# A decoder layer on one core: guards and stores moved from SyncE's queue to ScalarE's, and the links between two attention stages reordered

## The chip, the cores and the metric

The kernel runs on one core of one Trainium2 chip. The metric is the time of one execution on the device, in microseconds (us); the median of three runs is given, and a profiled execution beside it. The engines are TensorE (PE; its weight loads are PEld), VectorE (DVE), ScalarE (ACT), GpSimd (POOL) and SyncE (SP). In this kernel SP does nothing but wait for semaphores and issue DMAs. Each engine works through its own instructions in the order in which they are written, and waits on semaphores for the others.

## The reference

A post-norm decoder layer on x of shape (4, 1024, 256), with a context of 77 rows per batch entry:

```python
x = _layernorm(x + _L0_attn_ref(x, ...))          # causal self-attention, 16 heads of 16, 4 key heads
x = _layernorm(x + _L0_xattn_ref(x, ctx_1024, ...))  # cross-attention over the 77 context rows, 16 heads of 16
x = _layernorm(x + _L0_ffn_ref(x, ...))           # 256 -> 1024 -> 256, inputs and weights rounded to 8-bit steps

def _quant_per_tensor(x):
    scale = jnp.maximum(jnp.max(jnp.abs(x)), MIN_RANGE) / QP
    return (_ste_round(x / scale), scale)
```

Each of the two softmaxes subtracts a row's largest score. The kernel finds that maximum with a pass of its own on TensorE and VectorE, ahead of the scores that are exponentiated.

## The kernel before, in words

There are four parts: projections for the self-attention (`project`), self-attention, cross-attention (both in `attend`), and the feed-forward part (`ffn`). The change lies in `attend` alone, and nearly all of it between the end of the self-attention and the end of the cross-attention.

The sequence is cut into eight halves of 512 rows (`N = 8`), and the sixteen heads into four groups of four (`NG = 4`). Self-attention runs over 16 groups (batch entry, head group), each with 12 units of score, exp and value work. In the last two groups, the work on the first halves for the cross-attention is slipped in between the units (`first_halves(k)`, k from 0 to 23).

Cross-attention is a software pipeline: a loop over i from 0 to N + 2 (a **round**) and over g from 0 to 3 (a **step**, m = 4i + g). "Step (1, 2)" means i = 1, g = 2. In step m the engines do this for different halves at once:

- PE: `scores(m, 0)` and `scores(m, 1)`, `values(m-1)`, the transpose of the row maxima of step m + 2 (`turn`), the matmuls for the maxima of step m + 3 (`maxima`), and, by g, one of: query projection of half i + 2 (`project_q`), output projection of half i - 2 (`project_out("o_g")`), transposes, output projection of the self-attention for half i + 4 (`project_out("o_f")`).
- ACT: `exps(m, 0)`, `take_u(m-1)` (copies the weighted values with their sums out of PSUM into `u_sb`), `exps(m, 1)`, and by g the query's parts, normalisations and copies. `scores(m, 1)` may start only when `exps(m, 0)` is through, and `scores(m+1, 0)` only when `exps(m, 1)` is.
- DVE: `split(m+2)` writes the row maxima as two bf16 rows, the **guard**; then the maxima of step m + 3, residual additions, statistics, and the third part of the query.
- SP, in this order in every step: `store_u(m-1)` (waits for ACT's `take_u(m-1)`; one DMA of the sums into `sums`, one of the values to DRAM as `u_cross`), `load_guard(m+2)` (waits for DVE's `guard_done`; two DMAs from `guard` into rows of `q_aug`), and then by g the large transfers: queries to DRAM and back (`store_parts`, `load_q`, which waits for the landing of `store_parts`), the values and inverse sums of self- and cross-attention (`load_f_u`, `load_f_inv`, `store_inv`, `load_g_u`, `load_g_inv`), and `store_x2`.

`scores(m, 0)` waits for the guard of step m (`guard_in`), `maxima(m+3)` for its queries (`q_in`), `take_u(m)` for the landing of the store of step m - 2 (`u_sb` has two buffers).

The stretch between the last self-attention unit and `scores(0, 0)` is called the **link** here. PE has in it the maxima of steps 0 to 2, two transposes of half 2, `project_out("o_f", 3)` and then, before the round loop,

```python
pe.wait_ge(s["wo_g_in"], 16)
```

a wait for the cross-attention's output weights. PE's and ACT's banks in PSUM (`w_ps`, two) are given out by an ordered list (`banks`): the query projection of half 2 takes the bank that `project_out("o_f", 3)` filled, when DVE's `add_residual("f", 3)` has emptied it. The feed-forward weights (`w[0]` and `w[1]`, 1 MB each) are loaded in the link too, DVE takes their largest values (`w_largest`), POOL spreads them over the partitions, DVE makes the scale, ACT rounds the weights (two activations of 2048 columns) and DVE turns them into integers.

## Time and profile before

| | |
|---|---|
| median of 3 runs | 994.51 us (991.8 to 995.18) |
| the profiled execution's own time | 994.8 us |
| its span on the core | 993.1 us |
| busy: PE / DVE / ACT / POOL | 835.4 / 714.8 / 598.6 / 249.3 us |
| last self-attention matmul to the first `scores` | 601.64 to 629.89 us of the span |
| rounds 0 to 7 | 629.89 to 849.20 us |
| feed-forward part | 883.1 to 993.1 us |

Times "at 629.9" are microseconds from the span's start. A wait in the profile is the idle time of an engine before an instruction, with what ended it. The duration of an SP row (SPq) is that of issuing the DMA, not of the transfer. TensorE's clock has two levels, 1.2 and 2.4 GHz; the granted clock of a stretch is given as a share of the full one.

### The profile page before, as it was taken

Reading aid. Unit: us, or ns where it says so; the run is one execution under the profiler, and the core shown is the slowest. Engines: PE = TensorE matmul, PEld = TensorE weight load, DVE = VectorE, ACT = ScalarE, POOL = GpSimd, SP = SyncE. Lnnn points to the kernel's source line nnn. Section 1 sums busy time; section 2 is a strip of 40 time slices with the busy share of each in tenths; the row PEclk is TensorE's granted clock in tenths of the full one; section 3 lists DMA queues with packets and bytes.
Section 4 is the critical chain, followed back from the end, with each engine's and each line's share of the span. In section 5 each row is a group of like instructions: output and inputs, shape, how many; then the busy total and the mean of one; then the engine's idle time right before and its main releaser. Section 6 shows DMA issues by size and latency. Waiting matters only on the chain. (4 is left out here: it accounts for less than half of the span.)

```text
span 993.1 us, 17879 instructions
## 1 busy us (share of the span) xinstructions
PE 835.4 (84%) x5356; PEld 362.3 (36%) x5356; DVE 714.8 (72%) x2004; ACT 598.6 (60%) x844; POOL 249.3 (25%) x285
## 2 busy tenths in 40 slices
PE   7878579999899989999999897397899878469585
PEld 4534123333333333333333435144455434232253
DVE  3879949888688978888889414454767456259797
ACT  2623246676577656666766683185676647249885
POOL 2000021222122221122211453031332211218076
PEclk9968569999899999999999997587999869679799
DMA  7664343212222111222213227546767774312022
GB/s 234 191 194 146 117 124 99 80 52 68 75 83 84 50 51 65 89 68 68 67 44 102 60 89 163 160 130 186 194 194 199 195 194 146 127 43 85 1 75 96
DMA packets 84040, 111.45 MB, mean 112 GB/s; under 512 B 26981, under 2 KB 57962, under 8 KB 80874
## 3 DMA queue, kind: packets, MB, share of 16 engines
q1 hardware_dynamic: 83946, 110.27, 37.2%
q8 instruction: 50, 0.82, 0.3%
q14 instruction: 44, 0.36, 0.1%
HBM read 66.51 MB, written 42.94 MB: 110 GB/s over the span
## 5 line engine op out<-in xcount | busy, mean ns | idle before, releaser
L1234 ACT ACTIVATE tl_probs<-tl_scores_ps 128x1024 f32<-128x1024 f32 (+3 forms) x384 | 294.3, 813 | 161.3 <-PE tl_scores_ps L1055 160.5
L669 DVE CUSTOM_DVE_ANT_0 sa_unused<-sa_mx_ps,sa_mask 128x512 bf16<-128x512 f32 (+3 forms) x512 | 222.1, 486 | 36.9 <-PE sa_mx_ps L652 32.2
L652 PE MATMUL sa_mx_ps<-sa_k_aug,sa_q_aug 96*128 96x512 bf16 (+3 forms) x768 | 218.3, 346 | 21.2 <-DVE sa_part_max L669 11.7
L1055 PE MATMUL tl_scores_ps<-sa_q_aug,sa_k_aug 98*128 98x512 bf16 (+3 forms) x768 | 185.9, 333 | 22.8 <-DVE sa_guard L693 6.6
L673 DVE TENSOR_REDUCE sa_part_max<-sa_mx_ps 128x1 f32<-128x512 f32 x256 | 165.0, 683 | 28.0 <-PE sa_mx_ps L652 25.9
L1070 PE MATMUL tl_u_ps<-tl_probs,sa_v_aug 128*32 128x512 f32 (+3 forms) x1536 | 166.5, 506 | 1.6 <-POOL tl_probs L1429 1.5
L1429 POOL TENSOR_SCALAR_AFFINE_SELECT tl_probs<-tl_probs 128x512 f32<-128x512 f32 x128 | 81.4, 637 | 341.3 <-ACT tl_probs L1234 341.0
L652 PEld LDWEIGHTS sa_mx_ps<-sa_k_aug,sa_q_aug 96*128 96x128 bf16 x768 | 70.7, 99 | 176.3 <-DVE sa_part_max L669 104.9
L1287 ACT ACTIVATE tl_probs<-tl_scores_ps 77x1024 f32<-77x1024 f32 x64 | 65.0, 1015 | 68.2 <-PE tl_scores_ps L1133 68.0
L1055 PEld LDWEIGHTS tl_scores_ps<-sa_q_aug,sa_k_aug 98*128 98x128 bf16 x768 | 64.5, 99 | 97.9 <-ACT tl_probs L1234 37.6
L1133 PE MATMUL tl_scores_ps<-sa_q_aug,tl_k_aug 98*77 98x512 bf16 x128 | 44.3, 431 | 24.6 <-ACT tl_probs L1287 9.0
L1492 DVE TENSOR_TENSOR residual<-sa_mx_ps,residual 128x512 f32<-128x512 f32 x32 | 21.9, 690 | 57.6 <-PE sa_mx_ps L1091 57.6
L1524 DVE TENSOR_REDUCE tl_row_max<-tl_scores_ps 128x4 f32<-128x308 f32 x128 | 54.5, 465 | 11.4 <-PE tl_scores_ps L1117 11.2
L1070 PEld LDWEIGHTS tl_u_ps<-tl_probs,sa_v_aug 128*32 128x32 f32 x1536 | 30.6, 109 | 60.3 <-issue 40.3
L1091 PE MATMUL sa_mx_ps<-tl_wo_g,sa_k_aug 128*128 128x256 f32 x128 | 39.6, 467 | 12.1 <-POOL sa_k_aug L1393 12.1
L1117 PE MATMUL tl_scores_ps<-tl_k_aug,sa_q_aug 96*128 96x77 bf16 x512 | 35.1, 218 | 14.9 <-DVE tl_row_max L1524 7.5
L1723 PE MATMUL ff_ps<-wq_int,ff_hq 128*128 128x256 bf16 x256 | 36.6, 285 | 10.8 <-DVE ff_hq L1845 7.6
L1739 ACT ACTIVATE ff_h_all<-ff_ps,ff_b1s,ff_s 128x512 f32<-128x512 f32 x64 | 43.3, 955 | 3.1 <-PE ff_ps L1708 3.0
L365 ACT ACTIVATE pj_parts<-pj_rot 128x1024 bf16<-128x1024 f32 x8 | 8.5, 1057 | 60.5 <-DVE pj_rot L430 60.5
L286 PE MATMUL pj_q_ps<-pj_xT,pj_wq 128*128 128x512 f32 x64 | 36.0, 714 | 10.7 <-ACT pj_ab L341 5.4
L669 DVE DVE_READ_ACCUMULATOR2_ANT sa_part_max<- 128x1 f32 x512 | 41.8, 82 | 0.0
L1834 DVE TENSOR_REDUCE ff_hmax<-ff_h_all 128x1 f32<-128x1024 f32 (+1 forms) x33 | 39.0, 1187 | 3.9 <-ACT ff_h_all L1739 0.4
(153 smaller groups left out, 1054.4 us busy)
## 6 DMA issues: line engine op xcount, KB each, us to landing
u_self<-tl_u_sb SPq DMA_DIRECT2D x32, 256.0 KB, 2.5
u_cross<-tl_u_sb SPq DMA_DIRECT2D x32, 256.0 KB, 5.1
q_parts<-pj_parts SPq DMA_DIRECT2D x8, 768.0 KB, 3.8
sa_q_aug<-q_parts SPq DMA_DIRECT2D x16, 384.0 KB
xq_parts<-tl_parts SPq DMA_DIRECT2D x8, 768.0 KB, 6.6
sa_q_aug<-xq_parts SPq DMA_DIRECT2D x16, 384.0 KB, 5.2
pj_xT<-in_xT SPq DMA_DIRECT2D x8, 512.0 KB, 5.3
sa_q_aug<-q_parts SPq DMA_DIRECT2D x16, 256.0 KB
```

The lines of the kernel that those rows point to most:

```text
L652: mm = pe.matmul(self.mx_ps[:, f % NMAX, at:at + w], self.q_aug[0:ROWS, g, h, c * P:(c + 1) * P], self.k_aug[0:ROWS, g, k0:k0 + w], start= ...
L669: last = nc.vector.tensor_tensor_reduce(self.unused[:, f % self.NMAX, at:at + w], scores_in, self.mask[:, TH - w:TH], 1.0, -3.0e38, ALU.ad ...
L673: last = nc.vector.tensor_reduce(self.part_max[:, h, col:col + 1], scores_in, AX_X, ALU.max)
L1055: mm = pe.matmul(scores_ps[:, x, y, 0:w], k_self[0:ROWS + 2, g, kb * P:(kb + 1) * P], q_self[0:ROWS + 2, g, 2 * x + y, half * TH + q0:half ...
L1070: mm = pe.matmul(u_ps[32 * h:32 * h + VW, q0:q0 + w], v_self[:, g, kb, :], probs[:, u % NBUF, h, 0:w], start=(u in (0, NT)), stop=(u in (N ...
L1091: mm = pe.matmul(o_ps[:, k % 2 * D:(k % 2 + 1) * D], attn[:, n % 2, c, k * P:(k + 1) * P], wo[:, c, :], start=(c == 0), stop=(c == KC - 1))
L1133: mm = pe.matmul(st_ps[0:CT, y, :], k_aug[0:ROWS + 2, g, 2 * x + y, n // 2, :], q_aug[0:ROWS + 2, n % 2, g, 2 * x + y, :], start=True, sto ...
L1234: nc.scalar.activation(probs[:, u % NBUF, 2 * x:2 * x + 2, 0:w], scores_ps[:, x, :, 0:w], ACT.Exp, scale=QK_SCALE).then_inc(self_exp, 1)
L1287: nc.scalar.activation(probs[0:CT, m % 2, 2 * x:2 * x + 2, :], st_ps[0:CT, :, :], ACT.Exp, scale=QK_SCALE).then_inc(s["exp_done"], 1)
L1429: pool.affine_select(out=block_probs, in_=block_probs, compare_op=ALU.is_ge, fill=0.0, base=0, pattern=[[0, HG], [1, P]], channel_multipli ...
L1524: nc.vector.tensor_reduce(row_max[:, m % 2, :, c], mx_ps[:, c % 2, :, 0:CT], AX_X, ALU.max).then_inc(s["max_taken"], 1)
L1739: nc.scalar.activation(h_all[:, n, h, :], ps[:, h, :], ACT.Gelu, bias=b1s[:, h:h + 1], scale=s1[:, 0:1]).then_inc(gelu_done, 1)
```

## The change

Four edits, all of them in the order of instructions; no arithmetic is added or taken away.

1. `store_u(m-1)` and `load_guard(m+2)` for m + 2 of 2 and above leave SP's steps. ACT issues them, as the last things of its step m, guards first. The guards of steps 0 and 1 stay on SP.
2. The loads of the cross-attention's output weights go from the link to the start of the attention; the loads of the feed-forward weights go to step (0, 1), their largest values to the ends of steps (1, 0) and (1, 1), POOL's part to (1, 2), the scale to (1, 3), ACT's rounding from the end of (0, 3) to the end of (2, 0), DVE's integers to (2, 1) and (2, 3).
3. In SP's last self-attention group and link: `load_f_u(3)` and `load_f_inv(3)` come ahead of the queries' loads, `store_self` is no longer behind `store_parts(1)`, the guards of steps 0 and 1 stand between the queries' loads and no longer behind the sums.
4. DVE's `third_part(1)` comes after the first four maxima; POOL multiplies the values of half 3 (`normalise_f(3)`) inside the last self-attention group.

```diff
 # SP, last group (after == 0) and link
-                    store_parts(0)
-                    for a in range(2):
-                        load_q(0, a)
                     load_f_u(3)
+                    store_parts(0)
                     load_f_inv(3)
-                    store_parts(1)
-                    load_q(1, 0)
+                    for a in range(2):
+                        load_q(0, a)
                 store_self(b, g, 1)
 
             run_groups(sp, group)
+            store_parts(1)
+            load_guard(0)
+            load_q(1, 0)
+            load_guard(1)
             load_q(1, 1)
-            for side in range(2):
-                sp.wait_ge(self_stored[side], ALL_STORED)
-            for n in range(6, N):
-                load_f_sums(n)
-            load_guard(0)
-            load_guard(1)
...
 # SP, steps
-                    if step(m - 1):
-                        store_u(m - 1)
-                    if step(m + 2):
-                        load_guard(m + 2)
...
 # ACT
+            def store_u(m):
+                n, g = divmod(m, NG)
+                act.wait_ge(s["u_taken"], m + 1)
+                need(act, s["recip_done"], n - 1)
+                nc.scalar.dma_start(sums[32 * g:32 * g + 32, n % 2, :], u_sb[HD:P:VW, m % 2, :].rearrange(
+                    "h (j t) -> h j t", j=8)).then_inc(sums_in[m % 2], 16)
+                nc.scalar.dma_start(u_cross[n, g], u_sb[:, m % 2, :]).then_inc(u_stored[m % 2], 16)
+
+            def load_guard(m):
+                act.wait_ge(s["guard_done"], m + 1)
+                for k in range(2):
+                    nc.scalar.dma_start(q_aug[ROWS + k:ROWS + k + 1, m // NG % 2, m % NG].rearrange(
+                        "s h (c t) -> s (h c) t", t=P), guard[:, m % 2, k, :]).then_inc(guard_in[m % 2], 16)
...
+                    if step(m + 2):
+                        load_guard(m + 2)
+                    if step(m - 1):
+                        store_u(m - 1)
-                    if i == 0 and g == 3:
+                    if i == 2 and g == 0:
                         act.wait_ge(s["w_inverted"], 1)
...
 # DVE
-            invert_self_sums(6, N)
-            for k in range(2):
-                dve.wait_ge(s[f"w_in{k}"], 16)
-                nc.vector.tensor_reduce(w_largest[:, k:k + 1], w[k], AX_X, ALU.max,
-                                        apply_absolute_value=True).then_inc(s["w_max"], 1)
...
+                    if i == 1 and g < 2:
+                        dve.wait_ge(s[f"w_in{g}"], 16)
+                        nc.vector.tensor_reduce(w_largest[:, g:g + 1], w[g], AX_X, ALU.max,
+                                                apply_absolute_value=True).then_inc(s["w_max"], 1)
```

How the instructions stand on the engines before and after is shown at three places. The first is SP's queue in the link, before the change. `xq_parts<-tl_parts` is the store of half 1's queries, `sa_q_aug<-xq_parts` their loads, `u_self` the last values of the self-attention, `sa_q_aug<-tl_guard` the guards.

```order
L860 DMA xq_parts<-tl_parts 128x6x512
L871 DMA sa_q_aug<-xq_parts 48x1x4096
L871 DMA sa_q_aug<-xq_parts 32x1x4096
L871 DMA sa_q_aug<-xq_parts 16x4096
L923 DMA u_self<-tl_u_sb 128x512
...
L841 DMA tl_sums_f<-u_self 128x1x64 x2
L887 DMA sa_q_aug<-tl_guard 1x16x128 x4
L1003 DMA tl_wo_g<-in_xwo 128x2x256
L1006 DMA x2T_kept<-in_w1T 128x2x1024
```

The same place on SP after the change.

```order
L915 DMA u_self<-tl_u_sb 128x512
L860 DMA xq_parts<-tl_parts 128x6x512
L887 DMA sa_q_aug<-tl_guard 1x16x128 x2
L871 DMA sa_q_aug<-xq_parts 48x1x4096
L871 DMA sa_q_aug<-xq_parts 32x1x4096
L871 DMA sa_q_aug<-xq_parts 16x4096
L887 DMA sa_q_aug<-tl_guard 1x16x128 x2
```

The guard of step 0 now follows the store of the queries directly, that of step 1 follows the first load of half 1's queries, and the output weights and the feed-forward weights are no longer here.

The second place is ACT at the ends of steps (3, 0) and (3, 1), before the change. `tl_q` is the query, `tl_parts` its bf16 parts, `tl_probs` the exponentials, `tl_u_sb` the values taken.

```order
L1270 ACTIVATE tl_q<-sa_mx_ps,tl_q_bias 128x512
L1276 ACTIVATE tl_parts<-tl_q 128x1024
L1287 ACTIVATE tl_probs<-tl_scores_ps 77x1024
L1296 ACTIVATE tl_u_sb<-tl_u_ps 128x512
L1287 ACTIVATE tl_probs<-tl_scores_ps 77x1024
L1280 ACTIVATE tl_parts<-tl_q 128x1024
L1249 ACTIVATE residual<-residual,tl_ln_f 128x256 x4
L1287 ACTIVATE tl_probs<-tl_scores_ps 77x1024
```

The same place on ACT after the change.

```order
L1259 ACTIVATE tl_q<-sa_mx_ps,tl_q_bias 128x512
L1265 ACTIVATE tl_parts<-tl_q 128x1024
L1290 DMA sa_q_aug<-tl_guard 1x16x128 x2
L1283 DMA tl_sums<-tl_u_sb 32x1x64
L1285 DMA u_cross<-tl_u_sb 128x512
L1276 ACTIVATE tl_probs<-tl_scores_ps 77x1024
L1299 ACTIVATE tl_u_sb<-tl_u_ps 128x512
L1276 ACTIVATE tl_probs<-tl_scores_ps 77x1024
L1269 ACTIVATE tl_parts<-tl_q 128x1024
L1238 ACTIVATE residual<-residual,tl_ln_f 128x256 x4
L1290 DMA sa_q_aug<-tl_guard 1x16x128 x2
```

Four DMAs now stand between the last activation of a step and the first exponential of the next.

The third place is DVE in the link, before the change: `tl_q` and `tl_parts` for half 1, residual and statistics of half 2, the maxima.

```order
L1514 TENSOR_TENSOR tl_q<-tl_q,tl_parts 128x1024
L1519 TENSOR_TENSOR tl_parts<-tl_q,tl_parts 128x1024
L1492 TENSOR_TENSOR residual<-sa_mx_ps,residual 128x512 x2
L1499 BN_STATS tl_stats_f<-residual 128x6 x4
L1504 BN_AGGR tl_mv_f<-tl_stats_f 128x2 x4
L1507 TENSOR_SCALAR tl_ln_f<-tl_mv_f 128x4
L1509 TENSOR_SCALAR tl_ln_f<-tl_mv_f 128x4
L1524 TENSOR_REDUCE tl_row_max<-tl_scores_ps 128x4 x8
```

The same place on DVE after the change.

```order
L1522 TENSOR_TENSOR tl_q<-tl_q,tl_parts 128x1024
L1500 TENSOR_TENSOR residual<-sa_mx_ps,residual 128x512 x2
L1507 BN_STATS tl_stats_f<-residual 128x6 x4
L1512 BN_AGGR tl_mv_f<-tl_stats_f 128x2 x4
L1515 TENSOR_SCALAR tl_ln_f<-tl_mv_f 128x4
L1517 TENSOR_SCALAR tl_ln_f<-tl_mv_f 128x4
L1532 TENSOR_REDUCE tl_row_max<-tl_scores_ps 128x4 x4
L1527 TENSOR_TENSOR tl_parts<-tl_q,tl_parts 128x1024
```

The third part of half 1's query moved behind the residual, the statistics and four of the maxima.

## Rows read from the trace of the kernel before

**Rows 1.** Windows, two stretches: busy us (count) by engine, granted clock, DMA share, GB/s

```profile
601.64:629.89 28.25, 13.00 (x78) 9.62 (x74) 11.10 (x30) 3.87 (x7) 8.17 (x5) 0.65 0.67 161
...
667.60:849.20 181.60, 152.49 (x1003) 81.13 (x1003) 107.19 (x288) 114.91 (x163) 45.55 (x34) 0.87 0.67 187
```

**Rows 2.** Waits from 601.6 to 639.2: total us, times, longest us

```profile
PE tl_scores_ps L1133 <- DMA tl_wo_g<-in_xwo: 8.9, 1, 8.9
...
PE sa_mx_ps L1106 <- DVE residual L1492: 7.5, 1, 7.5
```

**Rows 3.** Timeline of the link: start us, us, engine, line [idle before <-releaser]

```profile
601.41 1.23 DVE L1519 TENSOR_TENSOR tl_parts<-tl_q,tl_parts 128x1024 bf16<-128x1024 f32 x1 [3.77 <-ACT tl_parts L1280]
...
602.67 0.40 SPq L860 DMA_DIRECT2D xq_parts<-tl_parts  x1
...
614.53 6.46 PE L1091 MATMUL sa_mx_ps<-tl_wo_f,tl_un_f 128*128 128x256 f32 x16 [0.89 <-POOL tl_un_f L1388]
615.16 1.86 SPq L871 DMA_DIRECT2D sa_q_aug<-xq_parts  x3
...
624.34 2.49 SPq L887 DMA_DIRECT2D sa_q_aug<-tl_guard  x4
626.88 0.59 SPq L1003 DMA_DIRECT2D tl_wo_g<-in_xwo  x1
...
629.90 1.07 PE L1133 MATMUL tl_scores_ps<-sa_q_aug,tl_k_aug 98*77 98x512 bf16 x2 [8.91 <-DMA tl_wo_g<-in_xwo]
...
636.17 2.29 DVE L1567 TENSOR_REDUCE tl_w_largest<-tl_probs 128x1 f32<-128x2048 f32 x1 [1.25 <-DMA tl_probs<-in_w2T]
...
639.20 3.75 PE L1106 MATMUL sa_mx_ps<-tl_xnT,tl_wq_in_order 128*128 128x512 f32 x4 [7.49 <-DVE residual L1492]
```

**Rows 4.** Waits from 667.6 to 849.2, rounds 1 to 7

```profile
PE tl_scores_ps L1133 <- ACT tl_probs L1287: 7.1, 15, 1.0
PE tl_scores_ps L1117 <- DMA sa_q_aug<-xq_parts: 7.0, 3, 3.3
PE tl_scores_ps L1133 <- DMA sa_q_aug<-tl_guard: 6.7, 2, 4.3
```

**Rows 5.** Timeline of round 1, around one late guard

```profile
674.00 1.21 SPq L856 DMA_DIRECT2D tl_inv_f<-inv_self  x2
...
676.36 1.20 SPq L887 DMA_DIRECT2D sa_q_aug<-tl_guard  x2
...
685.22 2.34 POOL L1388 TENSOR_TENSOR tl_un_f<-tl_un_f,tl_inv_f 128x1024 f32<-128x1024 f32 x1 [13.97 <-DMA tl_inv_f<-inv_self]
...
686.24 1.07 PE L1133 MATMUL tl_scores_ps<-sa_q_aug,tl_k_aug 98*77 98x512 bf16 x2 [4.31 <-DMA sa_q_aug<-tl_guard]
```

**Rows 6.** Lines 894, 896, 887: issue ns min/median/max, first and last start; landing

```profile
L894 SPq DMA_DIRECT2D tl_sums<-tl_u_sb x32: 566/578/607, 649.3 to 848.4; - x32
...
L896 SPq DMA_DIRECT2D u_cross<-tl_u_sb x32: 440/450/1463, 649.9 to 849.0; - x32
...
DMA to landing us min/median/max: 2.1/5.1/9.9
...
L887 SPq DMA_DIRECT2D sa_q_aug<-tl_guard x64: 503/589/1639, 624.3 to 836.7; - x64
...
DMA to landing us min/median/max: 1.7/2.7/9.2
```

**Rows 7.** Windows of rounds 1 and 3

```profile
667.60:698.00 30.40, 23.96 (x147) 12.43 (x148) 14.61 (x38) 17.15 (x24) 8.80 (x5) 0.78 0.63 169
...
727.60:752.80 25.20, 23.84 (x174) 14.11 (x173) 18.86 (x54) 18.81 (x28) 7.54 (x7) 1.00 0.68 200
```

**Rows 8.** ACT's timeline in round 3, around two step ends

```profile
732.32 1.06 ACT L1276 ACTIVATE tl_parts<-tl_q 128x1024 bf16<-128x1024 f32 x1
...
738.21 2.06 ACT L1249 ACTIVATE residual<-residual,tl_ln_f 128x256 f32<-128x256 f32 x4
740.17 1.00 ACT L1287 ACTIVATE tl_probs<-tl_scores_ps 77x1024 f32<-77x1024 f32 x1
```

More of the change, by code:

```diff
@@ L888, in load_guard @@
                         "s h (c t) -> s (h c) t", t=P), guard[:, m % 2, k, :]).then_inc(guard_in[m % 2], 16)
-            def store_u(m):
-                n, g = divmod(m, NG)
-                sp.wait_ge(s["u_taken"], m + 1)
-                need(sp, s["recip_done"], n - 1)
-                sp.dma_start(sums[32 * g:32 * g + 32, n % 2, :], u_sb[HD:P:VW, m % 2, :].rearrange(
-                    "h (j t) -> h j t", j=8)).then_inc(sums_in[m % 2], 16)
-                sp.dma_start(u_cross[n, g], u_sb[:, m % 2, :]).then_inc(u_stored[m % 2], 16)
             def store_inv(n):
@@ L984, in group @@
                 if after == 0:
+                    load_f_u(3)
                     store_parts(0)
+                    load_f_inv(3)
                     for a in range(2):
                         load_q(0, a)
[L988 to L991 removed]
                 store_self(b, g, 1)
             run_groups(sp, group)
+            store_parts(1)
+            load_guard(0)
+            load_q(1, 0)
+            load_guard(1)
             load_q(1, 1)
[L996 to L1010 removed]
             for i in range(N + 3):
@@ L1014, in _ @@
                     m = i * NG + g
-                    if step(m - 1):
-                        store_u(m - 1)
-                    if step(m + 2):
-                        load_guard(m + 2)
+                    if i == 0 and g == 0:
+                        for side in range(2):
+                            sp.wait_ge(self_stored[side], ALL_STORED)
+                        for n in range(6, N):
+                            load_f_sums(n)
+                    if i == 0 and g == 1:
+                        for k, name, chunks in ((0, "w1T", KC), (1, "w2T", HC)):
+                            sp.dma_start(w[k].rearrange("p (c n) -> p c n", c=chunks),
+                                         io[name].rearrange("(c p) n -> p c n", p=P)).then_inc(s[f"w_in{k}"], 16)
+                    if i == 1 and g == 0:
+                        sp.wait_ge(s["recip_f"], 3)
+                        for n in range(6, N):
+                            store_f_inv(n)
                     if g == 0:
@@ L1420, in first_halves @@
                     bias(0)
+                if k == 22:
+                    normalise_f(3)
             def group(b, g, after):
@@ L1442, in _ @@
             bias(1)
-            normalise_f(3)
             for i in range(N + 3):
@@ L1447, in _ @@
                         bias(i + 2)
-                    if g == 1 and i == 0:
+                    if g == 2 and i == 1:
                         pool.wait_ge(s["w_max"], 2)
@@ L1552, in _ @@
             invert_self_sums(2, 6)
-            for n in range(2):
-                rest(n)
-                third_part(n)
+            rest(0)
+            third_part(0)
+            rest(1)
             for a in range(2):
@@ L1561, in _ @@
                     maxima(m, c)
+                if m == 0:
+                    third_part(1)
                 if m >= 1:
                     split(m - 1)
-            invert_self_sums(6, N)
-            for k in range(2):
-                dve.wait_ge(s[f"w_in{k}"], 16)
-                nc.vector.tensor_reduce(w_largest[:, k:k + 1], w[k], AX_X, ALU.max,
-                                        apply_absolute_value=True).then_inc(s["w_max"], 1)
             for a in range(2):
@@ L1598, in _ @@
                                 largest(i - 3)
-                    if i == 0 and g == 2:
+                    if i == 0 and g == 1:
+                        invert_self_sums(6, N)
+                    if i == 1 and g < 2:
+                        dve.wait_ge(s[f"w_in{g}"], 16)
+                        nc.vector.tensor_reduce(w_largest[:, g:g + 1], w[g], AX_X, ALU.max,
+                                                apply_absolute_value=True).then_inc(s["w_max"], 1)
+                    if i == 1 and g == 3:
                         dve.wait_ge(s["w_all_max"], 1)
@@ L1603, in _ @@
                         nc.vector.reciprocal(w_inv[:, :], weights["scale"][:, 0:2]).then_inc(s["w_inverted"], 1)
-                    if i in (1, 2) and g == 0:
-                        k = i - 1
+                    if i == 2 and g in (1, 3):
+                        k = g // 2
                         dve.wait_ge(s["w_round"], k + 1)
```

12 lines of the change are left out of this document (1 added, 11 removed).

## Prediction

> **What bounds the kernel now.** I read the windows first, to see which stretches are not full. In the rounds of the cross-attention PE is busy 152.5 of 181.6 us, ACT 114.9 and DVE 107.2, at a granted clock of 0.87. In the link PE is busy 13.0 of 28.3 us, at 0.65 [rows 1]. So the link is half empty, and in the rounds PE leads and ACT is second.
>
> Then the waits of the link, for what ended them. PE stands 8.9 us before the first scores, put down to the load of the output weights, and 7.5 us before the query projection of half 2, put down to DVE's residual [rows 2]. The timeline says what was late. PE finishes `project_out("o_f", 3)` at 614.53 + 6.46 = 620.99. SP had issued the store of half 1's queries at 602.67, could issue their load only when it had landed, at 615.16, and came to the guards of steps 0 and 1 at 624.34 and to the output weights at 626.88; the first scores run at 629.90 [rows 3]. Guards and weights are late by their place in SP's queue. The second wait is DVE's: it stands for the feed-forward weights and reduces them (the second until 636.17 + 2.29 = 638.46) before the residual that frees the bank PE wants; PE goes on at 639.20 [rows 3].
>
> In rounds 1 to 7 PE waits 6.7 us for guards, 7.0 us for queries, 7.1 us for ACT's exponentials [rows 4]. The largest guard wait is no matter of issue: that guard was issued at 676.36, behind the inverse sums issued at 674.00, and both arrived together: POOL starts on those at 685.22, PE on its scores at 686.24 [rows 5]. Guards take 2.7 us to land at the median and 9.2 at most [rows 6]: they stand behind large transfers of SP's own queue.
>
> **The change, part by part.** I make the sum against the profiled execution's own 994.8 us (span 993.1); the median of the runs is 994.5, so 0.3 us apart.
>
> (a) The output weights are loaded long before, and the guards no longer stand behind the sums. PE's 8.9 us [rows 2] go if guard 0 is in `q_aug` when PE is through with `project_out("o_f", 3)`. `third_part(1)` now comes behind residual, statistics and four maxima, so the store of half 1's queries starts about 4 us later than 602.67; SP then issues guard 0 as soon as `split(0)` is done, at about 609. It stands behind that store, whose own landing took 12.5 us (602.67 to 615.16, [rows 3]) with six query loads ahead of it, and has a clearer queue now. 609 plus 2.7 to 9.2 [rows 6] gives 612 to 618, against 618 to 621 for PE: -8.9, at worst nothing of it lost.
>
> (b) DVE's third part waited 3.77 us for ACT at 601.41, and PE waited 0.89 us for POOL before `project_out("o_f", 3)` [rows 3]. With that wait out of DVE's way and POOL's product made earlier, the chain to PE's last projection starts sooner: between 0 and 4.7 us. The residual it does first needs PE's previous projection, which ends less than 2 us ahead of 601.41; I take -2.
>
> (c) The bank wait: -7.5 [rows 2]. DVE's two reductions of 2.29 us each [rows 3] come back at the ends of steps (1, 0) and (1, 1), where DVE is busy 14.6 of 30.4 us [rows 7]: cover enough; 0 to +4.6, I take +1. If that cover were gone they would cost the 4.6.
>
> (d) 2 MB of weights now load in step (0, 1) beside transfers that PE needs. Bounds: 0, and the whole 7.0 us that PE waits for queries in rounds 1 to 7 once more [rows 4]. Half 2's queries are not stored for another step and a half: +2. ACT's rounding moves from (0, 3) to (2, 0) with its length: 0 in the sum.
>
> (e) SP no longer waits for ACT in each step, and guards and value stores leave its queue. Guard waits: -6 of the 6.7 [rows 4]; least 0. Queries: their store, landing and load are a chain of their own: 0 (bound -7.0).
>
> At this place the Trainium skill speaks against the change: "DMA: Bandwidth & Descriptors", section "Issuing engines are not separate DMA queues", says that transfers issued by different engines run on the same 16 DMA engines and interleave, so that issuing from several saves the sequencer's time only. By that, term (e) would be 0 and the sum 6 us higher. The same page's "Queues, rings and completion order" says that SP and ACT each own a ring on each DMA engine, served in turn, which would let a guard pass a backlog. No row here shows ACT's ring.
>
> (f) The clock. Round 1 took 30.4 us at 0.78, round 3 25.2 us at 1.00 with more done [rows 7]. The low clock follows the link's idle stretches (0.65, [rows 1]). Less idling should bring it back sooner: between 0 and 10 us over rounds 0 to 2, beside the waits already counted; -3.
>
> (g) What ACT pays. Per step it issues the sums (0.58), the values (0.45) and two guards (0.59 each): 2.21 us; 32 steps make 70.7 us [rows 6]. This is the open price; no row of before shows a DMA on ACT. Low end 0, if its sequencer issues while the engine computes; high end 70.7, if it does not and all lies on the path. What the rows show: in round 3 ACT's activations run nose to tail at step ends, 2.06 us of normalising and then the exponential at once, 1.06 us of the query's first part and again at once [rows 8]. If issue overlaps what is already queued, the two ends with four normalisations leave 0.15 us each, the end with the first part 1.15, the end with two copies about 1.1: 2.6 us per round, 20 over eight. Behind the DMAs stand `exps(m+1, 0)`, and for it PE's `scores(m+1, 1)`. PE has maxima and a projection to do meanwhile, and ACT idles 66.7 of 181.6 us [rows 1], so I put half on the path: +10.
>
> The Trainium skill, "Advanced Engine Details and Errata", section "Sequencer and Instruction Queues", says that the sequencer pushes compute instructions into a queue and runs others itself, and that further instructions are read and queued while it does; with its queue depth of 8 for ScalarE the sequencer could run a whole step end ahead. By that, (g) is nearer 0 than 10. No run here shows it.
>
> Sum: -8.9 - 2 - 7.5 + 1 + 2 - 6 - 3 + 10 = -14.4, so 994.8 - 14.4 = 980.4. I say 980. The feed-forward part is not touched.
>
> **What is queued behind ACT's new waits.** `load_guard(m+2)` waits for DVE's `split(m+2)`, begun at DVE's step m; ACT's exponential of the next step stands behind it. `take_u(m)` waits for the landing of the values of step m - 2, now issued a step later. Steps are 6.3 us in round 3 (25.2 / 4, [rows 7]), landing is 5.1 at the median and 9.9 at most [rows 6], so a store has just about time. If it has not, that adds to (g).
>
> **The rivals.**
>
> *ACT's issue is free* (0.15): (g) 0 and the clock back more fully, (f) -6: 994.8 - 27.4 = 967. For it: ACT's idle is larger than the 2.21 us issued in a step (66.7 us over 29 steps is 2.3). Against: the step ends of [rows 8] have no idle.
>
> *Slower: ACT issues only between activations* (0.15). Place: every step end of the rounds. Of the 70.7 us half falls into idle, as in (g): +35 in place of +10, so 980.4 + 25 = 1005. It decides from the point where (g) passes 24.4 us, 0.76 us per step on the path. For it: ACT would hold 18.8 + 4 x 2.21 = 27.7 us of work in round 3, against its 25.2 [rows 7]. Against: in rounds 5 to 7 ACT has little to do.
>
> *A new wait in the link* (0.12). Guard 1 is now behind the first load of half 1's queries, and so behind the landing of a store that starts later. If that again takes 12.5 us [rows 3], from about 606 to 619, guard 1 is issued at 621 and lands at 624 to 630, while PE wants it about 6 us after 618. Up to 6 us, and more on the clock: +8, 988.
>
> *Guards land no sooner* (0.06): term (e) 0, 986.
>
> **How the numbers follow.** My case has 0.52. Its own range is 973 to 988: (g) between 4 and 18. The range for 8 in 10 takes in the free issue and the two delays and stops short of the slower rival's centre: 966 to 997. A measurement of this kernel can tell about 0.3%, 3 us, from no change. Faster (under 991.5): 0.50 of my case, 0.15 free issue, 0.09 and 0.05 of the two delays: 0.79. Slower (over 997.5): 0.14 of the rival. Same: the rest, 0.07.
>
> **What would show it.** In the changed profile the first scores at 616 to 620 in place of 629.9, and no wait of PE for the output weights or the residual: (a) to (c). Waits for guards under 1 us, and their landing never near 9: (e). A clock above 0.8 in rounds 0 and 1: (f). ACT's gap between the last activation of a step and `exps(m+1, 0)` under 1.2 us where PE is not late: (g); gaps of 2.2 us at every end would be the slower rival. The prediction is wrong if rounds 3 and 4, at full clock before, come out more than 2 us longer each, or if PE stands in the link for guard 1 or for ACT waiting on DVE's guard or on the landing of its own stores.

## The result, and the profile after

The changed kernel takes 987.29 us at the median of 20 runs (981.7 to 993.11), the kernel before, run beside it, 993.15 (20 runs, 986.36 to 999.37). The ratio is 0.9942, 95% interval 0.9923 to 0.9961: faster by 0.58%, some 5.8 us, where 14.4 were forecast. The sign is right and the time lies in the range; the size is less than half.

The profiled execution of after took 993.11 us (span 991.4), at the slow end of its runs, and it is already 2.45 us behind the profile of before ahead of the link (a store of the self-attention's values is issued at 583.99, before at 581.54). So I compare lengths of stretches, not times from the start.

The link first, as a timeline (start us, us, engine, line, and in brackets the idle time before it); it answers to [rows 3]:

```profile
609.71 0.38 SPq L860 DMA_DIRECT2D xq_parts<-tl_parts  x1
...
612.00 1.17 SPq L887 DMA_DIRECT2D sa_q_aug<-tl_guard  x2
613.41 1.82 SPq L871 DMA_DIRECT2D sa_q_aug<-xq_parts  x3
...
615.09 5.46 PE L1080 MATMUL sa_mx_ps<-tl_wo_f,tl_un_f 128*128 128x256 f32 x16
615.27 1.16 SPq L887 DMA_DIRECT2D sa_q_aug<-tl_guard  x2
...
620.38 0.60 PE L1122 MATMUL tl_scores_ps<-sa_q_aug,tl_k_aug 98*77 98x512 bf16 x2
...
621.21 1.10 PE L1095 MATMUL sa_mx_ps<-tl_xnT,tl_wq_in_order 128*128 128x512 f32 x2
```

`project_out("o_f", 3)` ends at 615.09 + 5.46 = 620.55 and the first scores stand right at its end, at 620.38 (the ends of matmuls are modelled); the query projection of half 2 follows at 621.21. Before it was 629.90 and 639.20. Both waits of [rows 2] are gone. The guard of step 0 is issued at 612.00, 2.3 us behind the store of the queries.

What the link gave, the rounds took back. Counted from the first exponential of one round to the first of the next, in us (round 7 to its last exponential):

| round | 0 | 1 | 2 | 3 | 4 | 5 | 6 | 7 | sum |
|---|---|---|---|---|---|---|---|---|---|
| before | 35.4 | 29.0 | 30.1 | 25.1 | 24.6 | 27.5 | 26.8 | 14.8 | 213.3 |
| after | 28.9 | 34.0 | 31.7 | 29.7 | 26.3 | 26.2 | 25.6 | 19.3 | 221.6 |

Windows of the link, of round 1 and of round 3 (us, then busy us and count of PE, PEld, DVE, ACT, POOL, granted clock, DMA share, GB/s), against [rows 1, 7]:

```profile
604.09:620.38 16.29, 11.50 (x78) 8.75 (x75) 10.12 (x25) 3.87 (x7) 5.86 (x4) 0.69 0.68 157
650.20:684.20 34.00, 26.03 (x152) 13.10 (x152) 20.89 (x42) 16.46 (x22) 3.93 (x4) 0.70 0.67 178
715.90:745.60 29.70, 25.32 (x180) 15.23 (x172) 20.63 (x53) 19.30 (x29) 10.16 (x8) 0.94 0.72 190
```

The link took 16.3 us in place of 28.2. Round 3, which ran at 1.00, now has 0.94, and PE idles 4.4 us in it against 1.4. PE's waits in the rounds (total us, times, longest), against [rows 4]:

```profile
PE tl_scores_ps L1122 <- ACT tl_probs L1276: 22.9, 21, 4.6
PE tl_scores_ps L1122 <- DMA sa_q_aug<-tl_guard: 8.0, 3, 5.7
```

PE waited 7.1 us for exponentials in rounds 1 to 7 before (9.0 with round 0); now 22.9 in rounds 0 to 7. The waits for queries are nearly gone (7.0 before, under 1 now), and a guard of round 0 costs 5.7. ACT's own timeline shows where the exponentials lose their time. Two step ends of round 3, with the DMAs that ACT issues (ACTq), against [rows 8]:

```profile
722.09 1.06 ACT L1265 ACTIVATE tl_parts<-tl_q 128x1024 bf16<-128x1024 f32 x1
722.10 1.59 ACTq L1290 DMA_DIRECT2D sa_q_aug<-tl_guard  x2
723.79 0.60 ACTq L1283 DMA_DIRECT2D tl_sums<-tl_u_sb  x1
724.42 0.46 ACTq L1285 DMA_DIRECT2D u_cross<-tl_u_sb  x1
724.99 1.02 ACT L1276 ACTIVATE tl_probs<-tl_scores_ps 77x1024 f32<-77x1024 f32 x1 [1.84 <-issue]
...
742.77 1.02 ACT L1276 ACTIVATE tl_probs<-tl_scores_ps 77x1024 f32<-77x1024 f32 x1 [0.29 <-PE tl_scores_ps L1122]
742.91 1.29 ACTq L1290 DMA_DIRECT2D sa_q_aug<-tl_guard  x2
743.69 1.08 ACT L1238 ACTIVATE residual<-residual,tl_ln_g 128x256 f32<-128x256 f32 x2
...
744.95 0.46 ACTq L1285 DMA_DIRECT2D u_cross<-tl_u_sb  x1
745.17 0.59 ACT L1238 ACTIVATE residual<-residual,tl_ln_g 128x256 f32<-128x256 f32 x1
745.66 1.01 ACT L1276 ACTIVATE tl_probs<-tl_scores_ps 77x1024 f32<-77x1024 f32 x1
```

At the first end the DMAs start with the activation that stands ahead of them and take 2.78 us; the activation covers 1.06, and the next exponential comes 1.84 us late. At the second, four normalisations are queued, the DMAs run under them, and nothing is lost. The "exposed" time below is this: what an unbroken run of DMA rows in ACT's timeline reaches beyond the end of the last activation that started ahead of it, summed over the steps. In after it is 40.2 us, 5.0 a round. It is an upper bound, since an activation that starts while such a DMA is being issued isn't counted as cover: time in which ACT issues and no activation runs at all is 31.9 us in after.

Two more rows of after: the landing of ACT's guards, and DVE's wait for the sums, which SP used to issue in time (no such wait before).

```profile
L1290 ACTq DMA_DIRECT2D sa_q_aug<-tl_guard x60: 511/602/1301, 626.5 to 835.3; - x60
...
DMA to landing us min/median/max: 1.6/3.8/9.1
```

```profile
DVE tl_recip L1548 <- DMA tl_sums<-tl_u_sb: 12.0, 5, 5.5
...
ACT tl_parts L1269 <- DVE tl_q L1522: 9.0, 2, 5.8
```

One thing more changed, on SP. The feed-forward weights stand in SP's step (0, 1), but with stores and guards gone nothing in SP's steps (0, 0) and (0, 1) waits for the rounds any more. In after SP issues them at 622.28, 1.9 us behind the first scores; in kernel 2 below, where SP has stores and guards again, at 634.42, 10.9 us behind them. They take 17.1 and 20.6 us to land in place of 5.6 and 8.1, and the late guard of round 0 falls into that time: written at 627.94, issued at 630.06, waited for until 636.25.

```profile
622.28 0.46 SPq L1002 DMA_DIRECT2D x2T_kept<-in_w1T  x1
...
630.06 1.15 ACTq L1290 DMA_DIRECT2D sa_q_aug<-tl_guard  x2
...
636.25 1.07 PE L1122 MATMUL tl_scores_ps<-sa_q_aug,tl_k_aug 98*77 98x512 bf16 x2 [5.73 <-DMA sa_q_aug<-tl_guard]
```

So four theories were open for the lost time: the **issuing** that is exposed on ACT (C), the **sums** that reach DVE late (D), the **guards** that are late or slow on ACT's queue (E, F), and, as the outsider, the **clock and the weights' loads** in the rounds (B). A fifth, SP running ahead into round 0, has no experiment of its own.

### The profile page after: what moved, and what is told of

The parts are those of the page before. It is cut to its first block and busy times, and to the rows that moved or that the text cites. A ratio compares the mean times of both kernels' runs of the same rounds, so it can differ in the third digit from the quotient of the medians.

```text
span 991.4 us, 17879 instructions
## 1 busy us (share of the span) xinstructions
PE 840.0 (85%) x5356; PEld 363.3 (37%) x5356; DVE 720.0 (73%) x2004; ACT 599.5 (60%) x844; POOL 246.7 (25%) x285
## 5 line engine op out<-in xcount | busy, mean ns | idle before, releaser
L673 DVE TENSOR_REDUCE sa_part_max<-sa_mx_ps 128x1 f32<-128x512 f32 x256 | 164.9, 682 | 28.2 <-PE sa_mx_ps L652 26.1
L1122 PE MATMUL tl_scores_ps<-sa_q_aug,tl_k_aug 98*77 98x512 bf16 x128 | 46.9, 454 | 31.2 <-ACT tl_probs L1276 22.9
L1059 PEld LDWEIGHTS tl_u_ps<-tl_probs,sa_v_aug 128*32 128x32 f32 x1536 | 30.6, 109 | 60.7 <-issue 40.3
L1080 PE MATMUL sa_mx_ps<-tl_wo_g,sa_k_aug 128*128 128x256 f32 x128 | 41.9, 488 | 10.9 <-POOL sa_k_aug L1400 10.9
L286 PE MATMUL pj_q_ps<-pj_xT,pj_wq 128*128 128x512 f32 x64 | 35.9, 713 | 10.9 <-DMA pj_xT<-in_xT 5.5
L1133 PE MATMUL tl_u_ps<-tl_probs,xv 77*32 77x512 f32 x256 | 41.9, 733 | 1.3 <-ACT tl_probs L1276 1.3
L1539 DVE CAST tl_guard<-sa_mx_ps 16x128 bf16<-16x128 f32 x32 | 8.8, 276 | 45.1 <-PE sa_mx_ps L1113 45.0
```

Source lines behind the costliest of these rows:

```text
L673: last = nc.vector.tensor_reduce(self.part_max[:, h, col:col + 1], scores_in, AX_X, ALU.max)
L1059: mm = pe.matmul(u_ps[32 * h:32 * h + VW, q0:q0 + w], v_self[:, g, kb, :], probs[:, u % NBUF, h, 0:w], start=(u in (0, NT)), stop=(u in (N ...
L1122: mm = pe.matmul(st_ps[0:CT, y, :], k_aug[0:ROWS + 2, g, 2 * x + y, n // 2, :], q_aug[0:ROWS + 2, n % 2, g, 2 * x + y, :], start=True, sto ...
```

## The experiments

Each kernel was timed against the kernel before on the same chip. The last column turns its ratio into us at 994.5.

| kernel | DMAs ACT issues per step | exposed us | PE waits for guards, us | ratio (95% interval) | us |
|---|---|---|---|---|---|
| changed | 4 | 40.2 | 8.0 | 0.9942 (0.9923 to 0.9961) | -5.8 |
| 1: edit 1 alone | 4 | 39.7 | 6.4 | 1.0106 (1.0068 to 1.0143) | +10.5 |
| 2: edit 1 undone | 0 | 0 | 4.6 | 0.9795 (0.9762 to 0.9827) | -20.4 |
| 3: guards alone on ACT | 2 | 10.2 | 15.8 | 0.9803 (0.9756 to 0.9849) | -19.6 |
| 4: stores alone on ACT | 2 | 10.6 | 0 | 0.9765 (0.9723 to 0.9806) | -23.4 |
| 5: stores first, guards after | 4 | 47.1 | 28.0 | 1.0038 (0.9998 to 1.0077) | +3.8 |
| 6: all four, at two places | 2 + 2 | 30.6 | 25.6 | 0.9914 (0.9878 to 0.995) | -8.6 |
| 7: guards alone, in four | 4 | 46.4 | 18.3 | 0.9966 (0.9927 to 1.0005) | -3.4 |
| 8: stores early, guards on SP | 2 | 8.2 | 1.3 | 0.9788 (0.9732 to 0.9844) | -21.1 |
| 9: all on SP, guards first | 0 | 0 | 2.2 | 0.9815 (0.977 to 0.986) | -18.4 |
| 10: stores alone, in four | 4 | 48.4 | 0 | 0.9943 (0.9917 to 0.9968) | -5.7 |
| 11: edit 2 alone | 0 | 0 | 11.4 | 0.9907 (0.9879 to 0.9934) | -9.2 |
| 12: edits 3 and 4 alone | 0 | 0 | 6.3 | 0.9953 (0.9929 to 0.9977) | -4.7 |

### 1 and 2: the issuing apart from the link

```diff
 # 1: the kernel before, with the moved calls alone; 2: the changed kernel, with the same moved back
-                    if step(m - 1):            # SP, head of a step
-                        store_u(m - 1)
-                    if step(m + 2):
-                        load_guard(m + 2)
+                    if step(m + 2):            # ACT, end of a step
+                        load_guard(m + 2)
+                    if step(m - 1):
+                        store_u(m - 1)
```

> The kernel before with edit 1 alone: ScalarE issues the guards and the stores of sums and values at the end of its steps, all else as before. Theory A (ScalarE's issuing at the step ends, and the sums arriving late for VectorE, gave the link's gain back): slower than before by 8 to 14 us, 1001 to 1007, with rounds 1 to 4 longer by 1.5 to 5 us each and VectorE waiting over 8 us for the landing of the sums. Theory B (the rounds of the changed kernel are longer for another reason: a lower clock after a busier link, and the weights' loads in them): within 3 us of before, 990 to 996, rounds 1 to 4 as before.

> The changed kernel with edit 1 undone: SyncE issues guards and stores in the steps as before, the link and the weights as changed. Theory A: the link's gain stays, faster than before by 14 to 20 us, 973 to 979, rounds 3 and 4 at 25 us each. Theory B: about as the changed kernel, 985 to 990, rounds 1 to 4 still longer than before's.

Edit 1 alone made the kernel slower, 1007.92 us against 996.05; without it the changed kernel took 976.05. Both times are as theory A (C and D together) had them. Some details are not: in kernel 1 rounds 1 to 4 grew by 1.3, 0.2, 5.5 and 2.7 us and DVE waited 6.5 us for the sums, where 1.5 to 5 each and over 8 were expected, and round 3 of kernel 2 took 27.1 us, not 25. B falls as the reason by itself: with the link and the weights' code as changed and nothing on ACT, the loss is gone, and rounds 0 and 3 have a granted clock of 1.00. Their windows in kernel 2:

```profile
624.40:646.00 21.60, 18.20 (x138) 9.73 (x139) 16.38 (x39) 15.52 (x21) 6.79 (x4) 1.00 0.74 240
...
705.50:732.60 27.10, 24.33 (x180) 14.12 (x174) 21.86 (x54) 19.03 (x30) 10.42 (x8) 1.00 0.77 208
```

Round 0 took 21.6 us at 1.00, against 28.9 at 0.76 in after. It is tempting to put the clock down to ACT's issuing or to PE's waits, but round 0 of kernel 4 (two DMAs a step on ACT) and of kernel 9 (none) speak against both:

```profile
619.40:641.00 21.60, 18.20 (x136) 9.70 (x138) 14.56 (x39) 15.57 (x22) 6.85 (x4) 1.00 0.77 238
...
616.80:641.40 24.60, 22.53 (x135) 11.93 (x138) 16.43 (x39) 15.84 (x22) 5.94 (x4) 0.79 0.80 238
```

Kernel 9 has 0.79 with ACT left alone and only 2.0 us of such waits of PE, kernel 4 has 1.00. So what sets the clock of round 0 stays open, and up to 3 us of a profiled execution hang on it (24.6 us against 21.6). Edit 1 costs 10.5 us on the old link (interval 6.8 to 14.2) and 0.9942 - 0.9795, 14.6 us, on the new one.

### 3 and 4: either half of edit 1

```diff
 # 3: store_u(m - 1) back at the head of SP's step; 4: load_guard(m + 2) back there
-                    if step(m + 2):            # ACT: 4 leaves this out
-                        load_guard(m + 2)
-                    if step(m - 1):            # ACT: 3 leaves this out
-                        store_u(m - 1)
```

> The changed kernel with the stores of sums and values back on SyncE at the head of its steps; ScalarE issues the guards alone. If the sums' lateness for VectorE is the larger cost: close to the kernel with edit 1 undone, 975 to 981, and no wait of VectorE for the sums. If the issuing time on ScalarE is: half of the loss stays, 981 to 985, with gaps of about 1.2 us at step ends.

> The changed kernel with the guards back on SyncE at the head of its steps; ScalarE issues the stores of sums and values alone, at its step's end. If the sums' lateness for VectorE is the larger cost: close to the changed kernel, 984 to 989, VectorE waiting 8 us or more for the sums. If the issuing time on ScalarE is: 980 to 984, as with the guards alone.

I had expected one of the halves to carry the loss, or each a part. Neither does: 977.81 and 973.36 us, both as fast as with nothing on ACT within the intervals, which are some 4 us wide to either side. In kernel 4 DVE still waits 8.9 us for the sums, and it costs nothing that can be measured: D is refuted as the main cause. In kernel 3 PE waits 15.8 us for guards, twice as long as in after, at 977.81 us. Two halves that cost 0.8 us and -3.0 make 14.6 together, so they don't add. A small cost of two is not excluded: from the last self-attention matmul to the end, the profiled executions of kernels 2, 3, 4 and 8 take 367.2, 373.4, 374.4 and 366.1 us, one execution each. Why they don't add can be seen at the end of a step in kernel 4:

```profile
711.02 1.06 ACT L1275 ACTIVATE tl_parts<-tl_q 128x1024 bf16<-128x1024 f32 x1
711.08 0.55 ACTq L1293 DMA_DIRECT2D tl_sums<-tl_u_sb  x1
711.66 0.65 ACTq L1295 DMA_DIRECT2D u_cross<-tl_u_sb  x1
712.41 1.02 ACT L1286 ACTIVATE tl_probs<-tl_scores_ps 77x1024 f32<-77x1024 f32 x1 [0.34 <-issue]
```

Two DMAs take as long as the activation ahead of them, 1.2 us against 1.06, and the exponential is 0.34 us late; four took 2.78 us, and it was 1.84 late. The cover is used up by the first two, and each further one lies bare: 10.2 and 10.6 us exposed with two, 40.2 with four. A second difference goes with it: in kernels 3 and 4 SP still waits for the rounds at its stores or guards, and issues the weights 10.3 and 8.8 us behind the first scores, not 1.9. Splitting the cause takes kernels that change the number of DMAs alone.

### 5 to 8: order, place, and number

```diff
 # 5: ACT's step end                        # 6: ACT, behind exps(m, 1); guards stay at the end
-  load_guard(m + 2); store_u(m - 1)        +  if x == 1 and step(m - 1):
+  store_u(m - 1); load_guard(m + 2)        +      store_u(m - 1)
...
 # 7: guards alone on ACT, each DMA cut by heads
-                for k in range(2):
-                    nc.scalar.dma_start(q_aug[ROWS + k:ROWS + k + 1, m // NG % 2, m % NG]...
+                for k in range(2):
+                    for h in range(2):
+                        nc.scalar.dma_start(q_aug[ROWS + k:ROWS + k + 1, m // NG % 2, m % NG, 2 * h:2 * h + 2]...
...
 # 8: as 6, with load_guard(m + 2) at the head of SP's step
```

> The changed kernel with ScalarE's four DMAs at a step's end in the other order: sums and values first, guards after. Theory C (the loss is issuing time that sticks out behind a step's last activation: four DMAs, 2.2 us, behind 0.6 to 1.1 us of work, 40.2 us in sum against 10.2 with two DMAs): the same time out, so within 4 us of the changed kernel, 985 to 992 when before is 994.5. Theory D (the loss is that VectorE gets the sums late, 12.0 us of waits for them, and through them the query's rest): the sums go out 1.2 us sooner, 4 to 9 us come back, 979 to 984.

> The changed kernel with ScalarE's four DMAs at two places of a step: sums and values right behind the step's second exponential, guards at the step's end. Theory C: each pair (1.1 us) lies under an activation of 0.6 to 1.1 us, so as with one pair alone: 974 to 980, and rounds 3 and 4 at 25 to 26 us. Rival E (what costs is that both kinds go through ScalarE's queue of DMAs, where a guard stands behind values): stays with the changed kernel, 985 to 990, with guards landing as late as there, 3.8 us at the median.

> ScalarE issues the guards alone, each of the two DMAs cut into two, so four DMAs at a step's end with the bytes of two; stores on SyncE. Theory C: 2.3 us of issuing behind a step's last activation as in the changed kernel, so most of the 14 us loss comes back: 986 to 994, with the sums in time for VectorE. Theory D and rival E: no loss beyond the guards alone, 975 to 981, since sums and values aren't on ScalarE.

> ScalarE issues the sums and values alone, right behind the step's second exponential and not at the step's end; guards on SyncE at the step's head. Theory C: nothing sticks out, 970 to 975, as the stores alone at the step's end or up to 4 us better, where exposed issuing there was 10.2 us. If the landing of the sums mattered too, VectorE's wait for them (8.9 us with the stores at the step's end) falls under 3 us.

Kernel 5 took 1000.91 us against 994.47: slower than after by nearly 1%. DVE's wait for the sums fell from 12.0 to 1.8 us, which brought nothing, so D is refuted again. The guards, now last of four, became PE's longest wait:

```profile
PE tl_scores_ps L1122 <- DMA sa_q_aug<-tl_guard: 28.0, 15, 6.5
```

Both C (985 to 992) and D (979 to 984) missed it: I had left out that a guard issued later in the step is itself late, 4.84 us after its write at the median in place of 3.03. Kernels 5 and 6 also have the early weights of after (issued 3.4 and 1.8 us behind the first scores, 19.0 and 17.3 us to land).

Kernel 6 (986.63) got back only 3 us, where C promised 9 to 15. The exposed time fell less than I thought, to 30.6 us: the store behind the exponential keeps ACT from the query's parts and copies that follow. And PE waited 25.6 us for guards. Its timeline shows both at one end:

```profile
730.98 1.02 ACT L1276 ACTIVATE tl_probs<-tl_scores_ps 77x1024 f32<-77x1024 f32 x1
731.14 1.42 ACTq L1285 DMA_DIRECT2D u_cross<-tl_u_sb  x1
732.66 0.60 ACT L1245 ACTIVATE tl_xnT<-sa_mx_ps 128x512 f32<-128x512 f32 x1 [0.66 <-issue]
732.77 0.62 ACTq L1290 DMA_DIRECT2D sa_q_aug<-tl_guard  x1
```

Issuing one store took 1.42 us here in place of 0.46, longer than its cover, and the guards followed it. Kernel 6 fits C in part and E in part (its guards took 4.5 us to land at the median, 3.8 in after).

Kernel 7 (989.39) is clearer: the guards alone, with the bytes of kernel 3 but four DMAs, lost 16 us to it (0.9966 - 0.9803), within C's range of 986 to 994, and D and E had foreseen no loss. There is no wait of DVE for the sums in it, and SP issues the weights 12.0 us behind the first scores. PE's wait for guards rose only from 15.8 to 18.3 us, that for exponentials from 9.7 to 15.7.

Kernel 8 (970.78) is no better than kernel 4 within the intervals: with two DMAs little was exposed to begin with. DVE's wait for the sums, 8.9 us in kernel 4, is gone in it, and that bought nothing measurable.

### 9: guards first on SyncE

```diff
 # the changed kernel, edit 1 undone, SP's order in a step turned round
+                    if step(m + 2):
+                        load_guard(m + 2)
+                    if step(m - 1):
+                        store_u(m - 1)
```

> The changed kernel with edit 1 undone and SyncE's own order in a step turned round: guards first, then sums and values; ScalarE issues nothing. Theory F (a guard is late by when it is issued, not by which engine's queue it is in: 2.1 us after it is written in the kernel before, 3.0 in the changed one, 0.03 where SyncE has the guards first and the stores are elsewhere): guards go out within 0.1 us of being written, PE's waits for them fall from 4.6 us to under 2, 968 to 976 with before at 994. Rival (SyncE needs to be relieved of the stores): no better than edit 1 undone with the old order, 974 to 979.

Counted from the last write of a guard by DVE to the issue of its DMA, for steps 2 and above, the median is 2.03 us before, 3.03 in after, 1.91 in kernel 2, 0.03 in kernels 4, 8 and 9, 3.72 in kernel 6 and 4.84 in kernel 5. So when a guard goes out is a matter of the place of its issue. That is not all of its lateness: kernel 3 has 2.36 us from write to issue, and PE waits 15.8 us. PE's waits for guards fell from 4.6 to 2.2 us with kernel 9, just above what I had put, but the time did not improve over kernel 2 (0.9815 against 0.9795, intervals overlapping): F is right on the guards, and they are not worth a measurable time.

### 10: four DMAs with the guards in time

```diff
 # kernel 4, each store in two; ACT's end of a step
-                nc.scalar.dma_start(u_cross[n, g], u_sb[:, m % 2, :]).then_inc(u_stored[m % 2], 16)
+                for x in range(2):
+                    nc.scalar.dma_start(u_cross[n, g, 64 * x:64 * x + 64], u_sb[64 * x:64 * x + 64, m % 2, :]
+                                        ).then_inc(u_stored[m % 2], 16)
 # the sums likewise, in two groups of two rows
```

> ScalarE issues the stores of sums and values alone at the step's end, each cut into two, so four DMAs with the bytes of two; guards on SyncE, in time. Theory C: four DMAs, 2.2 us, stick out over a step's last activation as in the changed kernel (40 us exposed in place of 10), so 12 to 17 us slower than the same stores in two DMAs (0.9765 of before): 983 to 988, though PE never waits for a guard. If what cost the 14 us was the guards' lateness, not the issuing: 971 to 976.

With kernel 7 this settles that the number of DMAs on ACT costs time. Guards on SP, on time in every step (PE has no wait for them), the same bytes as kernel 4, only four DMAs instead of two: 986.59 us, ratio 0.9943 against 0.9765, 17.7 us lost and within C's range. It is the changed kernel's ratio without any late guard, and with the weights issued 8.8 us behind the first scores, as in kernel 4. DVE waits 12.8 us for the sums in it, 8.9 in kernel 4; kernel 7, which has no such wait, shows that this isn't needed for the loss. A step end of it:

```profile
731.25 0.59 ACT L1263 ACTIVATE x2T_kept<-sa_mx_ps 128x512 f32<-128x512 f32 x1
731.83 0.91 ACTq L1294 DMA_DIRECT2D tl_sums<-tl_u_sb  x1
732.77 1.15 ACTq L1298 DMA_DIRECT2D u_cross<-tl_u_sb  x2
734.03 1.02 ACT L1286 ACTIVATE tl_probs<-tl_scores_ps 77x1024 f32<-77x1024 f32 x1 [2.19 <-issue]
```

and PE's first wait in it, as in after and with nearly the same sum, with that of kernel 4 below it:

```profile
PE tl_scores_ps L1132 <- ACT tl_probs L1286: 24.9, 24, 5.1
...
PE tl_scores_ps L1132 <- ACT tl_probs L1286: 12.4, 21, 1.0
```

One control is missing: no kernel cuts DMAs in two and leaves them on SP, so the cut's own cost isn't measured apart. The landing doesn't speak for one: the values took 4.1 us at the median in kernel 10, 5.5 in kernel 4.

### 11 and 12: the parts of the link

```diff
 # 11: the kernel before with edit 2 alone; 12: with edits 3 and 4 alone
+            sp.dma_start(wo_g[:, :, :], ...)   # 11: at the start; 12: still in the link
...
+            load_guard(0)                      # 12: between the queries' loads; 11: still behind the sums
```

> The kernel before with edit 2 alone: output weights loaded at the start of the attention, feed-forward weights and VectorE's reductions of them moved into rounds 0 and 1; SyncE's order and the guards as before. Scores start 2.5 to 3.5 us earlier (the guards, issued at 624.3, hold them now), and the bank wait of 7.5 us goes: faster by 7 to 12 us, 982 to 987 with before at 994. If the weights' loads in step (0, 1) cost what they cost in the link: within 4 us of before.

> The kernel before with edits 3 and 4 alone: SyncE's order in the last group and the link, VectorE's third part after four maxima, GpSimd's product earlier; all weights in the link as before. The guards are early but the output weights still come behind the queries' loads: scores 3 to 6 us earlier, the bank wait stays: faster by 4 to 9 us. If the terms simply add, this and edit 2 alone make the 20 us of both together; if each needs the other, they make less.

981.79 and 987.06 us: -9.2 and -4.7, both as expected. (The link itself took 26.7 us in kernel 11, 1.5 less than before where 2.5 to 3.5 were expected, and 22.2 in kernel 12.) Together with nothing on ACT they give -20.4, so 6.5 us come only from the two together. What holds PE in the link in 11 and in 12:

```profile
PE tl_scores_ps L1134 <- DMA sa_q_aug<-tl_guard: 8.3, 1, 8.3
```

```profile
PE sa_mx_ps L1106 <- DVE residual L1507: 6.8, 1, 6.8
PE tl_scores_ps L1133 <- DMA tl_wo_g<-in_xwo: 5.7, 1, 5.7
```

With the output weights gone from the link, the guard that stood just ahead of them in SP's queue holds the first scores for 8.3 us in place of the weights' 8.9. Only with both out of the way does the first wait of [rows 2] go.

## Why the prediction was right and wrong

**The link, terms (a) to (d) and (f): right in sum.** They summed to -8.9 - 2 - 7.5 + 1 + 2 - 3 = -18.4; kernel 2 measured -20.4 (interval -23.7 to -17.2). In after the first scores came at 620.38 with no wait, and kernels 11 and 12 show that (a) needs two edits at once. Term (d) had the weights in step (0, 1); that is where they went out in kernel 2, but not in after, where SP issued them at the start of round 0, and their landing grew from 5.6 and 8.1 us to 17.1 and 20.6. The prediction counted it as a gain in (e) that SP no longer waits for ACT, and left out what SP would then do sooner; what that costs isn't measured apart. Term (f) isn't shown by itself: the clock of round 0 was 0.73 before, 1.00 in kernels 2 and 4, but 0.80 in kernel 3, 0.79 in kernel 9 and 0.76 in after. In after, "a clock above 0.8 in rounds 0 and 1" failed, with 0.76 and 0.70.

**The step that failed is (g), what ACT pays.** Its mechanism was right: issuing runs under what is queued, and the rest lies bare at step ends. Its size was not: 2.6 us a round, 20 over eight, half on the path, +10. Measured are 5.0 a round, 40.2 over eight, with 14.6 us of time for edit 1 as a whole, and 17.7 where kernel 10 has the number of DMAs alone. "Half on the path" was near (17.7 / (48.4 - 10.6) = 0.47). The exposed time was wrong in three places:
- The end with two copies was put at 1.1 us, as if both copies covered. The DMAs start with the last activation, of 0.60 us, and the gap is 1.88 us at 740.98 and 2.08 at 766.92.
- I took medians of SP for issuing, 2.21 us a step. ACT's took 2.43 a step on average (77.9 us over 32 steps), and up to 3.6 for one group of four (707.57 to 711.15).
- I took round 3 for all. In rounds 5 to 7 several steps end on the exponential itself with nothing behind it, and 1.4 to 1.6 us lie bare there too (at 801.07, 826.78 and 834.76).

The two ends with normalisations cost nothing, as forecast.

**Term (e), -6 for the guards: right in its place, gone elsewhere.** In rounds 1 to 7 PE's wait for guards fell from 6.7 us to 2.3, but a guard of round 0, written at 627.9 and issued by ACT at 630.06, held PE for 5.7 us, till 636.25, where before no wait for a guard stood. Landing did not improve: 3.8 us at the median and 9.1 at most, against 2.7 and 9.2 [rows 6]; kernel 1, with before's link, has 2.5 at the median on ACT's queue. I had blamed SP's backlog alone. The guard of [rows 5] was written at 672.81 and issued at 676.36, and its second DMA landed at 686.19: 3.6 us were its place in SP's order, 9.8 its landing. Kernels 4, 8 and 9, where PE's wait for guards is 0 to 2.2 us on SP's own queue of large transfers and landing is no shorter (3.4 to 4.4 us at the median), show that moving it ahead of the wait for `take_u` in SP's order is enough; ACT's step end is a later place still (3.03 us after the write, against 2.03). The rule weighed at that place, that DMAs of several issuers share the same engines and only the sequencer's time is saved (the Trainium skill, "DMA: Bandwidth & Descriptors", section "Issuing engines are not separate DMA queues"), agrees with the trace: medians of landing are 3.8 us on ACT's queue and 3.6 us on SP's for the four guards left there.

So (e) and (g), +4 in the sum, measured +14.6, which is more than the whole of the miss: -18.4 + 4 = -14.4 against -20.4 + 14.6 = -5.8. How the 14.6 divide among the issuing, the later guards and SP's running ahead isn't measured; kernels 7 and 10 show that four DMAs on ACT are enough for a loss of that size, by their number and without late sums (7) or late guards (10).

**The rivals.** *ACT's issue is free* holds within the intervals for two DMAs a step (kernels 3, 4, 8) and fails for four. *Slower: only between activations* is refuted as a mechanism by the row of after at 742.91, where a guard is issued with four normalisations waiting; but its price, +25, was on the right side, and edit 1 alone is indeed slower. *A new wait in the link* did not come: guard 1 was issued at 615.27, 5.6 us after the store of the queries, since that store landed in under 4 us (609.71 to 613.41, when its load was issued). *Guards land no sooner* was true, with 0.06, by the medians of landing.

**The signs to look for.** Of those named, the gap at ACT's step ends (under 1.2 us if right, 1.84 to 2.08 found) and rounds 3 and 4 (over 2 us longer each if wrong; +4.6 and +1.7) pointed at (g); waits for guards under 1 us and no landing near 9 failed for (e), with 8.0 and 9.1. The overlap itself is what "Advanced Engine Details and Errata" of the Trainium skill says in "Sequencer and Instruction Queues", and the row at 742.91 agrees: the sequencer issued DMAs while queued activations had still to run.

## What to carry to other kernels

An engine that computes can issue a few DMAs for little or nothing, as many as fit under the activation that stands directly ahead of them; price them at each kind of step end, by the activation's row and not by the engine's idle share, and expect the next one to lie bare in full. Here two cost nothing that the timing could tell (about 4 us to either side), and four cost 12 to 24 us against none, 16 to 18 where only the number went from two to four, with the bytes unchanged. And ask what the relieved engine will do sooner: with its waits gone, SyncE issued 2 MB of weights at the very start of the rounds. For a small transfer that is late, ask first what stands ahead of it in its issuer's order: put first on SyncE it went out 0.03 us after it was written, with no change of engine. Five versions beat both kernels, and can't be told apart by their intervals: the link as changed with the guards, the stores or neither on ScalarE (973 to 978 us beside a before of 996), with the stores behind the exponential (971 beside 994), and with all on SyncE, guards first (972 beside 992).

## What the runs showed of the hardware that I had not expected

- ScalarE issues DMAs while it computes: in after, 22 of the 33 groups start 0.01 to 0.03 us after the start of the activation ahead of them. They can pass activations that stand ahead of them in the program and have still to run (742.91, 0.14 us into the exponential, with the four normalisations still to come).
- The time to issue one DMA varies: 0.46 us at the median for a store of the values, 1.42 at 731.14 in kernel 6; in after two guards took 1.18 us at most step ends and 1.59 at 722.10. The cause wasn't tried.
- The granted clock of a stretch differs between kernels that do the same work in it. In round 0 PE was busy 18.20 of 21.60 us at 1.00 in kernels 2 and 4, 22.53 of 24.60 at 0.79 in kernel 9, and 21.67 of 28.90 at 0.76 in after. The cause is open: neither ScalarE's DMAs nor PE's waits in the round order these kernels.
